# Loading and clearing for two attentions inside the layer norm ahead of them, and the own slice cut from normalised tokens

### What is the reference?

```python
t = _to_tokens(x)
t = t + _L2_attn_ref(_ln_t(t), ...)   # "a2": 8 heads of 32, 3136 queries
t = t + _L2_ffn_ref(_ln_t(t), ...)    # "m2": mixture of 8 experts
t = t + _L3_attn_ref(_ln_t(t), ...)   # "a3": 8 heads of 8
t = t + _L3_ffn_ref(_ln_t(t), ...)    # "m3"

def _ln_t(v, eps=1e-05):
    m = jnp.mean(v, axis=-1, keepdims=True)
    s = jnp.var(v, axis=-1, keepdims=True)
    return (v - m) / jnp.sqrt(s + eps)
```

### Which lines change?

`take_slice` and the layer norm `ln_q` go. A new class holds weights and fills of an attention. Its loads are issued, and its memory cleared, by the queues of SyncE and GpSimd in the layer norm ahead; its semaphores are held over both stages. For a3 the KS fill writes ones into rows 0 to 96 at once in place of zeros and then ones in row 96. The own slice is taken twice in `prepare_attention`: from `T2`, the normalised tokens, into `T3` (for the queries), and from `X2` into `X3` (for the residual).

```diff
-        take_slice(nc, core, X2, X3, pick)
-        layer_norm(nc, core, OWN, "ln_q", X3, T3)
-        normed = attend("a3", 8, OWN, T3)
+        normed = attend("a3", 8, OWN, T3, ((T2, T3), (X2, X3)))

-                    layer_norm(nc, core, ALL, f"{name}_ln", X2, T2, taug=Taug)
-                    prepare_attention(nc, core, f"{name}p", hd, d[f"{name}_q"], d[f"{name}_k"], d[f"{name}_v"], Taug, V, qk)
+                    setup = AttentionSetup(nc, core, during, StageSemaphores(nc, during), f"{name}s", hd,
+                                           *(d[f"{name}_{x}"] for x in "qkv"), V, qk, slices, pick)
+                    layer_norm(nc, core, ALL, f"{name}_ln", X2, T2, taug=Taug, setup=setup)
+                    prepare_attention(nc, core, f"{name}p", hd, setup, Taug, V, qk, slices)
```

In the layer norm (GpSimd behind the fills of `Taug`, SyncE ahead of its transfers):

```diff
+                if setup is not None:
+                    setup.clear(pool)
...
+                if setup is not None:
+                    setup.load(sp)
```

In `prepare_attention` (`own` is None for a2, where `FIRST_VALUES` is 0):

```diff
+        FIRST_VALUES = BANKS - 1 if slices else 0
...
         @block.tensor
         def _(pe):
...
+            for n in range(qk.n_keys):
+                project(n)
+            pe.wait_ge(w_here, 16)
+            if own is not None:
+                own.add_halves(pe, 0, ps[:, BANKS - 1, :])
+            for n in range(FIRST_VALUES):
+                values(n)
+            if own is not None:
+                pe.wait_ge(own.copied, 1)
+            for n in range(qk.n_keys, NJ):
+                project(n)
+            for n in range(FIRST_VALUES, NCH):
+                values(n)
+            if own is not None:
+                for k in range(2):
+                    pe.wait_ge(copied[k], len(range(k, NCH, 2)))
+                own.add_halves(pe, 1, ps[:, 0, :])
...
         @block.vector
         def _(dve):
             for n in range(NJ):
+                if own is not None and n == 2:
+                    own.choose(dve, 0, slices[0][0])
+                if own is not None and n == qk.n_keys:
+                    own.take(dve, 0, slices[0][1], ps[:, BANKS - 1, :])
...
+            if own is not None:
+                own.choose(dve, 1, slices[1][0])
             for n in range(1, NCH, 2):
                 copy_values(dve, dve.tensor_copy, n).then_inc(copied[1], 1)
+            if own is not None:
+                own.take(dve, 1, slices[1][1], ps[:, 0, :])
+                dve.wait_ge(own.copied, 2)
```

More of the change, by code:

```diff
@@ L825 @@
 OWN = Tokens(N // HALVES // SLICES, 392, 98)
-def take_slice(nc, core, X2, X3, pick_in):
+class OwnSlice:
     W = HALVES * OWN.n
     PLACES = ALL.n // W
[L832 to L865, removed]
@@ L868, in layer_norm, with __init__ @@
-def layer_norm(nc, core, tk, name, src, dst, gain=None, shift=None, onto=False, taug=None, ex=None):
+    def __init__(self, nc, core, held, sb, pick_in):
+        self.loaded, self.picked, self.summed, self.copied = (held(f"own_{w}") for w in ("loaded", "picked", "summed", "copied"))
+        self.pick, self.both = sb("own_pick", [P, self.PLACES]), sb("own_both", [P, C])
+        self.part = sb("own_part", [P, 2, self.W])
+        self.pick_in, self.both_in = pick_in, core.consts["both_halves"]
@@ new lines, in load @@
+    def load(self, sp):
+        sp.dma_start(self.pick[:], self.pick_in).then_inc(self.loaded, 16)
[8 more added lines that the diff above has]
+                                     ALU.mult, ALU.add).then_inc(self.picked, 1)
@@ new lines, in add_halves @@
+    def add_halves(self, pe, k, ps):
+        pe.wait_ge(self.loaded, 32)
+        pe.wait_ge(self.picked, self.PLACES * (k + 1))
+        for h in range(HALVES):
+            mm = pe.matmul(ps[rows(h), 0:OWN.n], self.both[:], self.part[:, k, OWN.n * h:OWN.n * (h + 1)],
+                           start=True, stop=True, skip_group_check=True)
+        mm.then_inc(self.summed, 1)
+    def take(self, dve, k, dst, ps):
+        dve.wait_ge(self.summed, k + 1)
+        dve.tensor_copy(dst[:], ps[:, 0:OWN.n]).then_inc(self.copied, 1)
@@ L874, in layer_norm @@
+def layer_norm(nc, core, tk, name, src, dst, gain=None, shift=None, onto=False, taug=None, ex=None, setup=None):
     TB, NB, QT = tk.block, tk.blocks, tk.tile
@@ L1055, with __init__, sb, load @@
 LAYOUTS = 6
-def prepare_attention(nc, core, name, hd, wq, wk, wv, taug, V, qk):
+class AttentionSetup:
+    def __init__(self, nc, core, ctx, held, name, hd, wq, wk, wv, V, qk, slices, pick_in):
+        def sb(what, shape):
+            return ctx.enter_context(nc.sbuf_tensor(f"{name}_{what}", shape, F32))
+        self.own = OwnSlice(nc, core, held, sb, pick_in) if slices else None
+        self.hd, self.qk, self.given, self.V = hd, qk, (wq, wk, wv), V
+        self.qk_here, self.w_here, self.cleared = (held(f"{name}_{what}") for what in ("qk_here", "w_here", "cleared"))
+        self.w = sb("wv", [CA, HEADS * values_width(hd)])
+        used = HEADS * NCH * values_width(hd)
+        if hd == COL:
+            clears = [(x[0:MAX_ROW, qk.NQ:qk.QW].bitcast(F32), 0.0) for x in qk.QS]
+            clears += [(x[MAX_ROW:MAX_ROW + 1, 0:N].bitcast(F32), 1.0) for x in qk.KS]
+        else:
+            clears = [(x[0:MAX_ROW, :].bitcast(F32), 0.0) for x in qk.QS]
+            clears += [(x[0:MAX_ROW + 1, 0:N].bitcast(F32), 1.0) for x in qk.KS]
+        clears += [(x[0:MAX_ROW + 1, N:NPAD].bitcast(F32), 0.0) for x in qk.KS]
+        self.clears = clears + [(V[:, used:], 0.0)]
+    def load(self, sp):
+        wq, wk, wv = self.given
+        for half in range(HALVES):
+            for x, wx in enumerate((wq, wk)):
+                sp.dma_start(self.qk.w[rows(half), x, :].rearrange("c (h m) -> c h m", h=HEADS),
+                             wx[:, :, 0:self.hd].rearrange("h c m -> c h m")).then_inc(self.qk_here, 16)
+        sp.dma_start(self.w[:], wv).then_inc(self.w_here, 16)
+        if self.own is not None:
+            self.own.load(sp)
+    def clear(self, pool):
+        for n, (x, value) in enumerate(self.clears):
+            if n >= 1:
+                pool.wait_ge(self.cleared, n)
+            pool.memset(x, value).then_inc(self.cleared, 1)
+def prepare_attention(nc, core, name, hd, setup, taug, V, qk, slices=()):
     VN = values_width(hd)
@@ L1064, in prepare_attention @@
         held = StageSemaphores(nc, ctx)
-        w_here, ready, qk_here, cleared, v_cleared = (
-            held(f"{name}_{what}") for what in ("w_here", "ready", "qk_here", "cleared", "v_cleared"))
+        ready = held(f"{name}_ready")
+        w, w_here, qk_here, cleared = setup.w, setup.w_here, setup.qk_here, setup.cleared
         copied = [held(f"{name}_copied_{e}") for e in ("act", "dve")]
@@ L1071, in sb @@
             return ctx.enter_context(nc.sbuf_tensor(f"{name}_{what}", shape, dt))
-        w = sb("w", [CA, HEADS * VN])
         ps = ctx.enter_context(nc.psum_tensor(f"{name}_ps", [P, BANKS, 512], F32))
         psJ = ctx.enter_context(nc.psum_tensor(f"{name}_psJ", [P, BANKS, 512], F32))
+        own = setup.own
+        FIRST_VALUES = BANKS - 1 if slices else 0
         block = ctx.enter_context(nc.Block())
@@ L1077, in prepare_attention @@
         NJ = len(qk.blocks)
[L1078 to L1084, removed]
         @block.sync
         def _(sp):
[L1088 to L1093, removed]
+            sp.wait_ge(cleared, len(setup.clears))
             for x, through in ((1, qk.n_keys), (0, NJ)):
@@ L1098, in _, with project @@
             sp.wait_ge(laid_out, 16 * LAYOUTS)
[L1100 to L1107, removed]
         @block.tensor
         def _(pe):
-            pe.wait_ge(qk_here, 16 * 2 * HALVES)
-            for n in range(NJ):
+            def project(n):
                 if n >= BANKS:
@@ L1116, in _, with values @@
                           start=True, stop=True).then_inc(projected, 1)
-            pe.wait_ge(w_here, 16)
-            for n in range(NCH):
+            def values(n):
                 if n >= BANKS:
@@ L1122, in _ @@
                           start=True, stop=True).then_inc(ready, 1)
+            pe.wait_ge(qk_here, 16 * 2 * HALVES)
+            for n in range(qk.n_keys):
[15 more added lines that the diff above has]
+                own.add_halves(pe, 1, ps[:, 0, :])
         def copy_values(eng, copy, n):
@@ L2150, in program, with attend @@
         T2 = sb("T2", [P, ALL.n])
-        def attend(name, hd, tk, T):
+        def attend(name, hd, tk, T, slices=()):
             VN = values_width(hd)
@@ L2160, in attend @@
                 qk = Projected(hd, HALVES * tk.n, 2 if tk is OWN else NB, (tk, T), (ALL, T2), osb)
-                with nc.sbuf_tensor(f"{name}_Taug", [CA, NPAD], F32) as Taug:
-                    layer_norm(nc, core, ALL, f"{name}_ln", X2, T2, taug=Taug)
-                    prepare_attention(nc, core, f"{name}p", hd, d[f"{name}_q"], d[f"{name}_k"], d[f"{name}_v"], Taug, V, qk)
+                with nc.sbuf_tensor(f"{name}_Taug", [CA, NPAD], F32) as Taug, ExitStack() as during:
+                    setup = AttentionSetup(nc, core, during, StageSemaphores(nc, during), f"{name}s", hd,
```

(3 more changed lines are left out.)

### What did one profiled run look like?

One profiled execution on the slowest core, in us unless ns is written; L12 is line 12 of the kernel. 1 busy time (PEld: TensorE's weight loads), 2 busy tenths in 40 slices (PEclk: granted clock), 3 DMA queues, 4 the chain that ended last, 5 costly groups with the idle time before them and its releaser, 6 DMA issues. The chain is left out here.

```text
span 2417.7 us, 46061 instructions; the slowest of 8 cores (2395.1 to 2417.7 us)
## 1 busy us (share of the span) xinstructions
PE 2106.6 (87%) x15663; PEld 1305.7 (54%) x15663; DVE 1610.5 (67%) x3990; ACT 1358.4 (56%) x3013; POOL 1148.3 (47%) x1039
## 2 busy tenths in 40 slices
PE   6799999358999999999999999999386996899983
PEld 3677777145555555555555555554145554455542
DVE  4687888356778777787877777784234662677842
ACT  2688988112666666666666666666022552366661
POOL 3112120001999999889999999999102003000000
PEclk7899999556999999999999999999685996699995
DMA  5222221102112122121212212010303000122101
GB/s 173 39 49 47 45 51 29 40 18 55 40 26 71 36 54 53 40 53 27 80 27 61 50 41 67 16 51 13 99 6 69 1 1 16 22 28 32 26 19 27
DMA packets 101009, 102.61 MB, mean 42 GB/s; under 512 B 71287, under 2 KB 89496, under 8 KB 97768
## 3 DMA queue, kind: packets, MB, share of 16 engines
q1 hardware_dynamic: 100776, 99.67, 18.2%
HBM read 44.37 MB, written 26.63 MB: 29 GB/s over the span
## 5 line engine op out<-in xcount | busy, mean ns | idle before, releaser
L1574 DVE TENSOR_REDUCE a_part_max<-a_psM 128x1 f32<-128x448 f32 (+1 forms) x1600 | 983.0, 671 | 304.5 <-PE a_psM L1440 304.1
L1547 ACT ACTIVATE a_prob<-a_psS 128x448 f32<-128x448 f32 (+1 forms) x1800 | 821.6, 542 | 363.0 <-PE a_psS L1454 358.0
L1440 PE MATMUL a_psM<-a_KS,a_QS 96*128 96x448 f32 (+1 forms) x1792 | 661.1, 391 | 25.7 <-DVE a_part_max L1574 13.4
L1454 PE MATMUL a_psS<-a_QS,a_KS 97*128 97x448 f32 (+1 forms) x1800 | 672.9, 391 | 11.0 <-DMA a_QS<-a_neg 3.9
L1348 POOL TENSOR_TENSOR a_sums<-a_sums,a_prob 128x448 f32<-128x448 f32 x448 | 522.5, 1166 | 64.2
L1348 POOL TENSOR_TENSOR a_sums<-a_prob 128x448 f32<-128x448 f32 x448 | 510.3, 1158 | 33.5 <-ACT a_prob L1547 33.4
L1454 PEld LDWEIGHTS a_psS<-a_QS,a_KS 97*128 97x128 f32 x1800 | 337.6, 189 | 267.5 <-ACT a_prob L1547 142.9
L1440 PEld LDWEIGHTS a_psM<-a_KS,a_QS 96*128 96x128 f32 (+1 forms) x1792 | 335.3, 191 | 118.1 <-DVE a_part_max L1574 75.7
L1469 PE MATMUL a_psO<-a_prob,a_V 128*32 128x448 f32 (+1 forms) x3456 | 397.0, 541 | 0.0
L525 ACT ACTIVATE na_S<-na_S,na_low 112x280 f32<-112x280 f32 x448 | 223.5, 524 | 41.4 <-DVE na_low L557 39.3
L459 PE MATMUL na_psT<-ident,na_S 112*100 112x112 f32 (+1 forms) x1344 | 202.8, 263 | 17.5 <-ACT na_probT L513 12.0
(11 more groups left out here) (290 smaller groups left out, 1889.6 us busy)
## 6 DMA issues: line engine op xcount, KB each, us to landing
scratch_a_part<-a_O SPq DMA_DIRECT2D x56, 224.0 KB
a_sides<-scratch_a_part SPq DMA_DIRECT2D x8, 1568.0 KB, 7.7
scratch_na_qk<-room SPq DMA_DIRECT2D x14, 448.0 KB, 2.7
na_QS<-scratch_na_qk SPq DMA_DIRECT2D x64, 98.0 KB
na_KS<-scratch_na_qk SPq DMA_DIRECT2D x64, 98.0 KB
a_KS<-a_k_hi SPq DMA_DIRECT2D x16, 392.0 KB
a_QS<-a_q_hi SPq DMA_DIRECT2D x16, 392.0 KB
scratch_a_den<-a_D SPq DMA_DIRECT2D x224, 1.8 KB
```

Source lines behind the costliest of these rows:

```text
L1440: mm = pe.matmul(psM[0:QC, bank + i, 0:KB], QS[u % qk.bufs][SPLIT_ROWS, QC * c:QC * (c + 1)], KS[u % qk.bufs][SPLIT_ROWS, KB * kb:KB * (kb ...
L1454: pe.matmul(psS[:, n % RING, 0:TB], KS[u % qk.bufs][r, P * c:P * (c + 1)], QS[u % qk.bufs][r, TB * s:TB * (s + 1)], start=True, stop=True) ...
L1547: act.activation(prob[:, n % PROBS, :], psS[:, n % RING, 0:TB], ACT.Exp, scale=scale).then_inc(exp_done, 1)
L1574: dve.tensor_reduce(part_max[0:QC, seg[0] % 2, at:at + len(pairs)], psM[0:QC, bank:bank + len(pairs), 0:KB], AX.X, ALU.max).then_inc(item_ ...
```

### How long did it take before?

| | |
|---|---|
| time, median of 3 runs | 2418.0 us (2414.5 to 2421.31) |
| span of the profiled execution, slowest core | 2417.7 us |
| spans of the eight cores | 2395.1 to 2417.7 us, mean granted clock 0.900 to 0.908 |
| busy over the span | TensorE 87%, VectorE 67%, ScalarE 56%, GpSimd 47% |
| `take_slice`, VectorE: scale / scale and add / copy | 0.63 / 1.03 / 0.57 us |
| `take_slice`, TensorE: halves added | 1.57 us |
| table load of ScalarE ahead of the root in `ln_q` | 1.28 us |
| the same in a3's own norm, right behind | none |
| prepare a3, VectorE: last key block's low part begins | 2049.49 us, 1.03 us for two |
| prepare a3: pace of a value chunk, ScalarE and VectorE in turn | about 0.43 us |
| GpSimd fills in prepare a3 | 2.36 us (QS) + 16.71 us (KS) |
| GpSimd fills in prepare a2 | 0.36 us (QS) + 5.90 us (KS) |

### Did it help?

Run time went down by 1.1%.

The kernel takes 2392.5 us (median of 6 runs) against 2419.65 us before (median of 6): a ratio of 0.9891, with a 95% interval of 0.9871 to 0.9911, so by the ratio 26 us less, 21 to 31 by the interval. In some executions the cores of one die run at a lower granted clock and the time is some per cent longer, as in one of the six after (2504.7 us); ratios, intervals and the times of the experiments leave such executions out. The profiled execution spans 2391.3 us on its slowest core.

The account below looks back on a forecast made before the run. Where the change acts, no engine is long busy: chains of short steps across barriers set the time, so everything removed counts. 5.3 + 15.4 - 1.3 + 4.3 - 1.2 - 1.4 = 21.1 us gained, thus 2397 us, range 2389 to 2407.

Parts of the forecast that it names:

- The two small stages: Ahead of the third attention's norm, from 2002.18 to 2017.55: they go, a gain of 15.4 us.
- Their table load: ScalarE's table load of 1.28 us from the removed stages comes back in the third attention's own norm: 1.3 us lost.
- The weight wait of the third attention: Wait for weights from 2038.96 to 2043.31 goes once they are loaded in the norm: 4.3 us gained.
- The prepare stage: Third attention, first projection to attention: the chain with both slice choices and value copies takes 26.5 us against 25.3, 1.2 lost.
- the key split with the choice between: First link of the third attention's prepare chain: keys split with the first slice chosen between, about 9 us.
- That the fills fit into the norm: GpSimd's fills for the third attention, under 12 us, fit into its norm of 21 us.
- The second attention's weight wait: Weights issued at 550.40, first projection at 555.71: loading them in the norm gains 5.3 us, and the gain stays.
- The added barriers: Semaphores held over two stages need one more clearing and barrier per attention: 0.7 us each, 1.4 us lost.
- The way to the other side: TensorE's granted clock shifts in the long second attention: 1.8% more on some 1270 us costs 23 us, giving 2420 us.

### Why the forecast of 2397 us held, and which of its steps did not

The kernel was forecast at 2397 us in a range of 2389 to 2407 and measured 2392.5; 21 us were to be gained, and 26 were. The main cause of the outcome is what was cut ahead of the third attention: from the end of the mixture to that attention the cores took 68.2 us before and 42.2 us after. Of the 26.0 us, 15.3 are the two small stages (the cut of the own slice and its norm), 4.4 the weight wait, and 6.2 TensorE's clock in the large norm; the fills gave 7.9 us and the slice's new place took 7.8 of them. With the change made everywhere but at the second attention the kernel took 2391.5 us, the same within the noise.

- The two small stages, said to give 15.4 us: right, 15.3.
- Their table load, said to come back in the large norm at a cost of 1.3 us: here the step failed twice. The load came back, but cost nothing that shows: the large norm took 15.1 us with it, and 15.1 without it when the two stages were put back and TensorE kept busy through them by extra matmuls. And the norm was costed at the clock of before (0.50, 1.2 GHz), but it ran at 0.92, since now the mixture, which keeps TensorE busy, stands right ahead. With the two stages put back alone the norm took 21.3 us, and the extra matmuls brought it back to 15.1. So this term is not a loss of 1.3 but a gain of 6.2 us (on one of the eight cores, where the clock fell within the norm, 3.3).
- The weight wait of the third attention, 4.3 us: right. With the loads and fills moved and nothing else for that attention its norm fell from 25.8 to 21.3 us.
- The prepare stage, said to grow by 1.2 us: 25.2 us against 25.3. The make-up was right: the fills no longer hold the stage, the slice lengthens it, and its last link is the second slice's copy as forecast. The chain was drawn 1.3 us too long in its first link: the key split with the choice between took 7.7 us, not 9.
- That the fills fit into the norm: right, without them it was only 0.2 us shorter. Their place mattered more than any step said: with the fills alone put back beside the slice the stage took 4.2 us more. VectorE's scaling took 2.46 us in place of 0.61, and TensorE ran at a granted clock of 0.62 in place of 0.80 up to the end of the queries; that the first brought on the second is likely but not shown.
- The second attention's weight wait, 5.3 us, said to stay gained: this step failed. Its norm did shrink by 4.8 us, but made alone the change there gave a ratio of 1.0014 (0.9997 to 1.0030), and with it alone undone the kernel took 2391.5 us against 2392.5. The stretch behind, up to the end of the mixture, was on average 3.4 us longer on cores that had the change (1420.3 against 1416.9), at a lower granted clock (0.9437 against 0.9463). Over the 64 profiled cores the length of this stretch falls with its clock, and with that taken into account 0.7 us of the 3.4 are left. Why the clock was lower is open.
- The added barriers, 0.7 us each: mis-sized. Behind the second attention's values the gap to the next stage went from 0.74 to 1.10 us, so 0.4.
- The way to the other side, a lower clock in the second attention, put at 1270 us or so with 23 us at stake: not seen in the size feared, and the attention is shorter than it said. It took 1121.2 us on average before and 1122.2 after.

That the time fell inside the range is in part luck, two errors of opposite sign: 7.5 us too little for the large norm (6.2 for its clock, 1.3 for the table load), and some 5 us too much for the second attention. The prepare stage and the barriers were mis-sized by about 1 us each.

### What carries over to other kernels?

Here a stage of small matmuls ran at the clock that the stage ahead left behind, so removing two mostly idle stages between a dense one and a short one was worth 6.2 us beside their own 15.3; read the granted clock on both sides of a border before pricing what stands there. When a wait is removed in front of a stretch of 1400 us, check the gain at the end of it, by doing that part alone, and not at the border where it shows. And keep large fills on GpSimd away from such a scaling on VectorE: the same fills cost 0.2 us in the norm and 4.2 us beside the slice.

### What did the runs show of the hardware that was not expected?

- The granted clock outlived the border between two stages: after a mixture at 1.00 and 1.9 us in which TensorE had nothing to do, the norm began at 1.00 (2.4 GHz) on all eight cores. On seven it stayed there to the norm's last matmul and fell behind it, while the last tokens were laid out; on the slowest, core 4, it fell within the norm. Windows of core 1 after, three stretches of its norm:

```profile
1998.10:2003.10 5.00, 4.19 (x32) 2.90 (x34) 1.75 (x4) 2.61 (x5) 4.83 (x5) 1.00 0.28 21
2003.10:2008.10 5.00, 5.00 (x78) 4.29 (x74) 2.65 (x7) 1.64 (x5) 4.88 (x3) 1.00 0.28 65
2008.10:2013.10 5.00, 0.05 (x2) 0.00 (x0) 0.56 (x1) 0.00 (x0) 4.00 (x6) 0.78 0.44 101
```

- Twelve matmuls of no use, put into TensorE's waits in the two small stages, made these stages shorter, 13.9 us against 15.3, besides the 6.2 us in the norm behind.
- A VectorE scaling of 784 columns took four times its time beside a fill of GpSimd, 2.46 us against 0.61; a scale-and-add of the same size took the same 1.03 us beside the next fill.
